# Second batch's statistics moved behind the first softplus inputs, and its factor rows taken from TensorE to a DRAM row

## The chip, the cores and the metric

The kernel runs on the 8 cores of one Trainium2 chip. Each core gets two of the 16 sequences and the same weights, and the cores exchange nothing. The metric is the device time of the slowest core, in microseconds (us).

## The reference, cut to what matters

```
xn   = layernorm(x)                                   # no scale, no shift
norm = xn * rsqrt(max(sum(xn*xn), 1e-12))             # each token to unit length
sim  = norm @ norm.T                                  # 2048 x 2048 per sequence
cnt  = softplus(sum(relu(sim), -1) @ W1 + b1)         # one number per token -> 1024 features
out  = x + concat(xn, cnt) @ W2
         + gelu(xn @ U1 @ V1 + fb1) @ U2 @ V2 + b2
```

Shapes per core: x is 2 x 2048 x 1024 in f32, W2 is 2048 x 1024, the rank of the feed-forward is 256, its width 4096. The matmuls run in bf16.

## The kernel before, in words

The program of each engine is written out by hand, and semaphores order them. A *batch* (b) is one of the core's two sequences. Its 2048 tokens are 16 tiles (i) of 128, in four token groups (t) of 512.

Stage 1, similarities (`sims`, L298). Each tile is normalised into `xntok`, transposed on TensorE (L280) into a PSUM bank `tb`, and copied by ScalarE (`transposed`, L720) into `xT`. Row i of the similarities takes the tiles 0 to i only (L317); the other half comes from symmetry. VectorE (`sim_row`, L543) takes relu, multiplies by the factor row `bc` (the inverse length r of each column's token, the same in all partitions) and sums along the row. For the mirrored half ScalarE scales each chunk by the row's own r (`below`, L764) into a ring of four tiles `scaled`, and GpSimd adds it up (`add_below`, L905) in `acc`, which lies in `cf`. An op of `below` waits until the chunk four before it was added.

Stage 2, projection (L329) to `pT`: ScalarE copies the PSUM banks (`projected`, L771) after the last op of `below`.

Stage 3, per token group: the hidden layer (`ffn`: L346, ScalarE's Gelu L872, L354), then the output (`out_group`): for the first two tiles the part of the tokens (L386), of the ranks (L393) and of the counters (L400), then the other two tiles one after another. The ranks wait for the copies of the rank sums, `qT` (L706 on VectorE, L875 on ScalarE); the counters wait for `cf`, the softplus (Exp and Ln on ScalarE, `soft_in` L591 to L595 and `soft_out` L600 on VectorE). In the first token group, TensorE also spreads the row sums over all partitions (`spread`, L338, at hidden chunks 8, 9, 12 and 13) into the two `tb` banks; `counters` (L582) on VectorE copies them to `bc`, and the third spread waits for the copy of the first.

The second batch is prepared inside stage 3 of the first: per token group VectorE takes the statistics of four tiles (`stats`, L476 to L478) and from them scale, offset and r (`column_math`, L509 to L525), then normalises the four tiles (`normalise`, L608); TensorE transposes them between the output matmuls of `out_group`. Their x goes twice through two buffer slots: once for the statistics, once for the normalisation. All these loads are issued by SyncE (`sync_program`), whose queue works in order: a load whose slot isn't free holds up everything behind it.

In the first batch `r_root(m)` on ScalarE gives the r of some tiles, `r_parts(m)` on GpSimd splits it into two bf16 parts, and TensorE (`r_rows`, L293) and ScalarE (`r_copy`, L752) make the row in `bc` of them. In the second batch `split2` (L530, L531), `r_rows(1, t)` after each output group, and `r_copy(1, t)` do it.

GpSimd also issues the loads of the weights (`load_u1` to `load_w2`, and V2) between its adds. Row 15 needs `normalise(15)` on ScalarE, which before stands behind `below(0, 11)`.

Of the kernel before, what the change touches and what calls it, by code (L numbers as in the profile page):

```python
# [74 lines left out]
def build_program():  # L75
# [12 lines left out]
    b2 = nc.dram_tensor("b2", [1, D], F32, kind="ExternalInput")  # L88
    idb = nc.dram_tensor("idb", [128, 128], BF16, kind="ExternalInput")
    out = nc.dram_tensor("out", [NB, SEQ, D], F32, kind="ExternalOutput")  # L90

# [72 lines left out]
    stat_done = [sem(f"stat_done{i}") for i in range(2)]  # L164
    r_split = [sem(f"r_split{i}") for i in range(2)]
    rb_full = sem("rb_full")
    rb_copied = sem("rb_copied")
# [60 lines left out]
    def sync_program(e):  # L228
        def tile_in(b, i, slot):
            e.dma_start(out=slots[slot], in_=x[b, i * 128:(i + 1) * 128, :]).then_inc(x_full[slot], 16)  # L230

        def residual(n):
            if n < 4:
                e.wait_ge(xn_full[0], 16)
            else:
                e.wait_ge(st_done[n % 4], 16 * (n // 4))
            tile_in(n // 16, n % 16, res_slot(n))

        for i in range(16):
            if i >= 12:  # L240
                e.wait_ge(xn_full[0], i - 12 + 1)
            tile_in(0, i, i % 12)
        for dst, src in ((w1c, W1), (b1c, b1), (fb1c, fb1)):
            e.dma_start(out=dst[:, :], in_=src[:, :]).then_inc(const_in, 16)
        e.dma_start(out=b2b[:, :], in_=b2bc).then_inc(b2_in, 16)
        for n in range(4):
            residual(n)
        for g in range(4):
            for j in range(4):
                if g == 0 and j < 2:  # L250
                    e.wait_ge(xn_full[0], 13 + j)
                elif j < 2:
                    e.wait_ge(xn_full[1], 4 * g - 2 + j + 1)
                else:
                    e.wait_ge(bn_done[1], 4 * g + j - 2 + 1)
                tile_in(1, 4 * g + j, j % 2)
            for j in range(4):
                if j < 2:
                    e.wait_ge(bn_done[1], 4 * g + j + 2 + 1)
                else:  # L260
                    e.wait_ge(xn_full[1], 4 * g + j - 2 + 1)
                tile_in(1, 4 * g + j, j % 2)
            for n in range(4 * g + 4, 4 * g + 8):
                residual(n)
        for n in range(20, 32):
            residual(n)
        for h in range(2):
            e.wait_ge(out_done, 63 + h)
            e.dma_start(out=out[1, 15 * 128:16 * 128, h * 512:(h + 1) * 512],
                        in_=slots[res_slot(31)][:, h * 512:(h + 1) * 512]).then_inc(last_stored, 16)  # L270
        e.wait_ge(last_stored, 32)

    def tensor_program(e):
# [85 lines left out]
        def ffn(b, t):  # L359
# [7 lines left out]
            for fc in range(32):  # L367
                if fc + LAG < 32:
                    hidden(b, t, fc + LAG)
                if fc == 0:  # L370
                    if 4 * b + t > 0:
                        e.wait_ge(qc_done[0], 4 * b + t)
                        e.wait_ge(qc_done[1], 4 * b + t)
                    e.wait_ge(rb_copied, NF + t if b == 0 else NF + 4)
                    if 4 * b + t == 0:
# [30 lines left out]
        def out_group(b, t):  # L406
# [14 lines left out]
            for i in (4 * t + 2, 4 * t + 3):  # L421
                for h in range(2):
# [3 lines left out]
                    if b == 0 and h == 0:  # L426
                        transposes(1, i)
            if b == 0:
                r_rows(1, t)

# [30 lines left out]
    def vector_program(e):  # L461
# [8 lines left out]
        def settle(ins):  # L470
            e.wait_ge(v_col, after(ins))
# [30 lines left out]
        def column_math(t):  # L502
# [16 lines left out]
            for it in range(3):  # L519
# [3 lines left out]
                                              op0=ADD, op1=MUL))  # L523
            invs, r = columns(nr[1], j0, j1, 0), columns(nr[1], j0, j1, 1)
            e.scalar_tensor_tensor(out=biasn[1][:, j0:j1], in0=mean, scalar=-1.0, in1=invs,  # L525
                                   op0=MUL, op1=MUL).then_inc(stat_done[1], 1)
            split2(r, rcol[:, j0:j1, 0], rcol[:, j0:j1, 1]).then_inc(r_split[1], 1)

        def split2(src, hi, lo):
            settle(e.tensor_copy(hi, src))  # L530
            return e.tensor_tensor(out=lo, in0=src, in1=hi, op=SUB)  # L531

        def sim_row(b, i):
            g = i // 4
            for k in range(g + 1):
                bank = bank_full(e, ("sim", b, i, k))
                w = 512 if k < g else (i % 4 + 1) * 128
                if k == g:
                    e.wait_ge(rb_copied, copied_for(b, i))
                n, _, before = CH[b, i, k]  # L540
# [5 lines left out]

        def copied_for(b, i):
            return NF + 4 if b == 1 else next(m for m, (_, j1) in enumerate(FACTORS) if i < j1) + 1

# [75 lines left out]
        for b in range(NB):  # L625
# [60 lines left out]
            whole_sums(b)  # L686
            if b == 0:
                for i in range(4):
                    stats(1, i, i % 2, loads_before(i, False))
                column_math(0)  # L690
            for k in range(4):
# [3 lines left out]
            for t in range(NT):  # L695
                for q in range(4):
                    soft_in(b, t, q)
                if b == 0:
                    if t > 0:
                        for i in range(4 * t, 4 * t + 4):  # L700
                            stats(1, i, i % 2, loads_before(i, False))
                        column_math(t)
                    normalise(4 * t)
                    normalise(4 * t + 1)
# [10 lines left out]
    def scalar_program(e):  # L715
# [73 lines left out]
        inv_root(1)  # L789
        normalise(1)  # L790
        inv_root(2)
        transposed(0, 0)
        normalise(2)
        inv_root(3)
        transposed(0, 1)
        normalise(3)
# [3 lines left out]
        normalise(4)  # L800
        transposed(0, 3)
        inv_root(5)
        r_copy(0, 0)
        normalise(5)
# [13 lines left out]
        transposed(0, 7)  # L818
        r_copy(0, 2)
        inv_root(9)  # L820
        normalise(9)
        below(0, 2)
        below(0, 3)
# [27 lines left out]
        below(0, 10)  # L851
        below(0, 11)
        transposed(0, 14)
        normalise(15)
        below(0, 12)
        transposed(0, 15)
# [5 lines left out]
        for b in range(NB):  # L862
            if b == 1:
                e.wait_ge(r_split[1], 4)
                for i in range(16):
                    below(1, i)
            for t in range(NT):
                projected(b, t)
            for t in range(NT):
# [10 lines left out]
                if b == 0:  # L880
                    for i in range(4 * t, 4 * t + 4):
                        transposed(1, i)
                    r_copy(1, t)

    def gpsimd_program(e):
# [40 lines left out]
        r_parts(2)  # L926
        add_below(0, 1)
        r_parts(3)
        add_below(0, 2)
        load_u1()  # L930
        add_below(0, 3)
        add_below(0, 4)
        load_v1(0)
        r_parts(4)
        add_below(0, 5)
        load_v1(1)
        load_v1(2)
        add_below(0, 6)
        load_v1(3)
        r_parts(5)  # L940
        add_below(0, 7)
        load_u2(0)
        add_below(0, 8)
        load_u2(1)
        add_below(0, 9)
        load_u2(2)
        load_u2(3)
        add_below(0, 10)
        load_w2(0)
        load_w2(1)  # L950
        add_below(0, 11)
        load_w2(2)
        load_w2(3)
        add_below(0, 12)
        load_w2(4)
        load_w2(5)
        add_below(0, 13)
        load_w2(6)
        load_w2(7)
        e.dma_start(out=v2sb[:, :].rearrange("p (c r) -> p c r", c=2), in_=v2v).then_inc(v2_in, 16)  # L960
        add_below(0, 14)
        add_below(0, 15)
# [71 lines left out]
```

## Time and profile before

| | |
|---|---|
| median of 3 runs | 680.14 us (679.66 to 680.6) |
| profiled execution | 679.74 us |
| span of its slowest core, core 2 | 678.2 us (all cores: 675.3 to 678.2) |
| TensorE matmuls busy | 640.4 us (94%) |
| ScalarE, VectorE, GpSimd busy | 382.1, 316.6, 187.7 us |
| TensorE in the chain that ended last | 84% |

How to read it: a matmul's busy time counts from its start to its modelled end, so the busy share says when TensorE had work, not how well it did it. The span runs from the first to the last instruction of the core. Views used are the slices of the page (each 1/40 of the span, 16.96 us), the timeline of an engine (start, duration, what it did, and in brackets the idle time before it and what ended it), and the page's list of DMA issues.

### The profile page before, as it was taken

Reading aid. Unit: us, or ns where it says so; the run is one execution under the profiler, and the core shown is the slowest. Engines: PE = TensorE matmul, PEld = TensorE weight load, DVE = VectorE, ACT = ScalarE, POOL = GpSimd, SP = SyncE. Lnnn points to the kernel's source line nnn. Section 1 sums busy time; section 2 is a strip of 40 time slices with the busy share of each in tenths; the row PEclk is TensorE's granted clock in tenths of the full one; section 3 lists DMA queues with packets and bytes.
Section 4 is the critical chain, followed back from the end, with each engine's and each line's share of the span. In section 5 each row is a group of like instructions: output and inputs, shape, how many; then the busy total and the mean of one; then the engine's idle time right before and its main releaser. Section 6 shows DMA issues by size and latency. Waiting matters only on the chain.

```text
span 678.2 us, 10538 instructions; the slowest of 8 cores (675.3 to 678.2 us)
## 1 busy us (share of the span) xinstructions
PE 640.4 (94%) x3217; PEld 307.0 (45%) x3280; DVE 316.6 (47%) x673; ACT 382.1 (56%) x550; POOL 187.7 (28%) x170
## 2 busy tenths in 40 slices
PE   1899899399999999999999999999999999999998
PEld 1555444144444444444445544444444444444443
DVE  4786377563375366428533434634351325136131
ACT  4987746176388257718842343478247608825750
POOL 1037994001500330051024666300240051024001
PEclk9999999699999999999999999999999999999999
DMA  8828999410543354145415000000240051024003
GB/s 239 288 41 136 148 249 173 130 63 31 187 158 124 109 203 125 63 163 179 156 65 184 1 1 0 2 1 1 92 157 1 0 187 63 1 93 156 1 1 123
DMA packets 25269, 69.42 MB, mean 102 GB/s; under 512 B 2688, under 2 KB 7808, under 8 KB 25216
## 3 DMA queue, kind: packets, MB, share of 16 engines
q1 hardware_dynamic: 12384, 43.02, 19.8%
q0 software_dynamic: 12688, 25.69, 15.7%
q8 instruction: 29, 0.48, 0.3%
q14 instruction: 24, 0.20, 0.1%
q10 hardware_dynamic: 144, 0.03, 0.0%
HBM read 61.40 MB, written 16.78 MB: 115 GB/s over the span
## 4 chain that ended last, share of the span: by engine, by line
PE 84%; DVE 4%; issue 4%; ACT 3%; DMA 3%; POOL 1%; ACTq 0%; DVEq 0%; SPq 0%; POOLq 0%
PE s L386 16%; PE s L400 16%; PE q L354 16%; PE s L346 15%; PE s L317 12%; PE s L393 4%; DMA stage<-x 3%; PE s L329 2%; PE tb L280 1%; DVE csum L558 1%; POOL cf L905 1%; ACT xT L720 1%; ACT scaled L764 1%; ACT xntok L746 1%; PE tb L338 1%
## 5 line engine op out<-in xcount | busy, mean ns | idle before, releaser
L872 ACT ACTIVATE hb<-s,fb1c 128x512 bf16<-128x512 f32 x256 | 172.3, 689 | 112.9 <-PE s L346 112.9
L354 PE MATMUL q<-hb,u2sb 128*128 128x512 bf16 x501 | 147.2, 381 | 0.6
L346 PE MATMUL s<-pT,v1sb 128*128 128x512 bf16 x502 | 147.0, 380 | 0.5
L317 PE MATMUL s<-xT 128*128 128x512 bf16 (+3 forms) x626 | 120.6, 350 | 4.5 <-ACT xT L720 3.3
L386 PE MATMUL s<-w2sb,xT 128*128 128x512 bf16 x502 | 116.2, 379 | 0.5
L400 PE MATMUL s<-w2sb,cf 128*128 128x512 bf16 x500 | 115.7, 379 | 0.6
L977 POOL DMA_DIRECT2D out<-stage x31 | 17.8, 574 | 353.0 <-DVE stage L617 346.5
L617 DVE TENSOR_TENSOR stage<-s,stage 128x512 f32<-128x512 f32 x64 | 42.0, 688 | 124.2 <-PE s L400 124.2
L968 POOL TENSOR_TENSOR stage<-stage,b2b 128x1024 f32<-128x1024 f32 x32 | 76.1, 2380 | 60.2 <-DMA stage<-x 41.8
L317 PEld LDWEIGHTS s<-xT 128*128 128x128 bf16 x640 | 60.2, 99 | 61.4 <-issue 5.1
L905 POOL TENSOR_TENSOR cf<-cf,scaled 128x512 f32<-128x512 f32 (+2 forms) x72 | 77.5, 1094 | 23.6 <-ACT scaled L764 23.1
L354 PEld LDWEIGHTS q<-hb,u2sb 128*128 128x128 bf16 x512 | 50.2, 98 | 61.3 <-issue 1.8
L400 PEld LDWEIGHTS s<-w2sb,cf 128*128 128x128 bf16 x512 | 50.1, 98 | 60.4
L346 PEld LDWEIGHTS s<-pT,v1sb 128*128 128x128 bf16 x512 | 50.1, 98 | 60.3 <-issue 1.1
L386 PEld LDWEIGHTS s<-w2sb,xT 128*128 128x128 bf16 x512 | 49.8, 98 | 58.5
L720 ACT COPY xT<-tb 128x1024 bf16<-128x1024 bf16 x32 | 31.7, 1002 | 57.2 <-PE tb L280 57.0
L600 DVE TENSOR_TENSOR cf<-cf,stage 128x1024 bf16<-128x1024 bf16 x32 | 22.2, 692 | 59.2 <-ACT cf L778 59.2
L764 ACT ACTIVATE scaled<-pT,nr 128x512 f32<-128x512 bf16 (+3 forms) x47 | 29.4, 644 | 33.5 <-DVE pT L543 22.6
L543 DVE SCALAR_TENSOR_TENSOR pT<-s,bc 128x512 bf16<-128x512 f32 (+3 forms) x52 | 30.6, 605 | 36.1 <-PE s L317 30.2
L778 ACT ACTIVATE cf<-stage 128x1024 bf16<-128x1024 f32 x32 | 33.8, 1057 | 2.9
L280 PE MATMUL tb<-identbf,xntok 128*128 128x128 bf16 x256 | 20.5, 230 | 15.3 <-ACT xntok L746 15.3
L591 DVE TENSOR_SCALAR stage<-bc,w1c,b1c 128x512 f32<-128x512 f32 x64 | 33.9, 572 | 0.0
(74 smaller groups left out, 464.4 us busy)
## 6 DMA issues: line engine op xcount, KB each, us to landing
stage<-x SPq DMA_DIRECT2D x80, 512.0 KB, 4.5
out<-stage POOLq DMA_DIRECT2D x31, 512.0 KB, 3.1
w2sb<-W POOLq DMA_DIRECT2D x8, 512.0 KB, 24.3
v1sb<-V POOLq DMA_DIRECT2D x4, 512.0 KB, 8.3
u2sb<-U POOLq DMA_DIRECT2D x4, 512.0 KB, 8.8
b2b<-b SPq DMA_DIRECT2D x1, 512.0 KB, 13.7
u1sb<-U POOLq DMA_DIRECT2D x1, 512.0 KB, 7.6
v2sb<-V POOLq DMA_DIRECT2D x1, 512.0 KB, 32.1
```

Of the source, the lines that this page charges most:

```text
L317: ins = e.matmul(sbank[bank][:, 0:w], own[:, dc * 512 + s_ * 128:dc * 512 + (s_ + 1) * 128], other[:, dc * 512:dc * 512 + w], start=(dc == ...
L346: ins = e.matmul(sbank[bank][:, :], v1sb[:, rc * 4096 + fc * 128:rc * 4096 + (fc + 1) * 128], pT[t][:, rc * 512:(rc + 1) * 512], start=(rc ...
L354: ins = e.matmul(qbank[rc][:, :], u2sb[:, fc * 256 + rc * 128:fc * 256 + (rc + 1) * 128], hbf[fc % 4][:, :], start=(fc == 0), stop=(fc == 31))
L386: e.matmul(sbank[bank][:, :], src[:, dc * 512 + s_ * 128:dc * 512 + (s_ + 1) * 128], w2sb[:, dc * 1024 + h * 512:dc * 1024 + h * 512 + 512 ...
L400: ins = e.matmul(sbank[bank][:, :], cf[:, dc * 512 + s_ * 128:dc * 512 + (s_ + 1) * 128], w2sb[:, (8 + dc) * 1024 + h * 512:(8 + dc) * 102 ...
L591: ins = e.tensor_scalar(out=z32[q][:, j * 512:(j + 1) * 512], in0=bc[:, t * 512:(t + 1) * 512], scalar1=w1c[:, dc:dc + 1], scalar2=b1c[:, ...
L617: e.tensor_tensor(out=dst, in0=sbank[bank][:, :], in1=dst, op=ADD).then_inc(out_done, 1)
L720: e.copy(dst[:, :, s_ * 128:(s_ + 1) * 128], tbf[bank].rearrange("p (c f) -> p c f", c=8)).then_inc(tb_free[bank], 1)
L764: e.activation(out=scaled[n % 4][:, 0:w], in_=simbuf[chunk % SIM_BUFS][:, 0:w], func=AFT.Copy, scale=nr[b][:, 16 + i:17 + i]).then_inc(sca ...
L872: e.activation(out=hbf[fc % 4][:, :], in_=sbank[bank][:, :], func=AFT.Gelu_apprx_tanh, bias=fb1c[:, fc:fc + 1]).then_inc(s_free[bank], 1)
L905: e.tensor_tensor(out=part, in0=part, in1=scaled[n % 4][:, 0:w], op=ADD).then_inc(acc_done, 1)
L968: e.tensor_tensor(out=slots[slot], in0=slots[slot], in1=b2b[:, :], op=ADD).then_inc(res_ready, 1)
```

## The change

Five edits.

1. In the first batch VectorE no longer takes the statistics of the second batch's tiles 0 to 3 ahead of `counters`. They now come after the four `soft_in` of token group 0, as they already did in the groups 1 to 3.
2. The factor rows of the second batch no longer go through TensorE and ScalarE. `split2`, `r_rows(1, t)`, `r_copy(1, t)` are gone. SyncE writes the 512 values of r of a token group from `nr` to a row in DRAM, waits for that, and loads the row into all partitions of `bc`. It does so between the second loads of tiles 4g+1 and 4g+2.
3. ScalarE's order in the first batch: `transposed(0, 0)` and `transposed(0, 1)` one place earlier, `r_copy(0, 0)` ahead of `inv_root(5)`, `below(0, 2)` ahead of `inv_root(9)`, and `below(0, 11)` behind `normalise(15)`.
4. GpSimd's order: U1 after row 1, `r_parts(4)` behind the add of row 5, `r_parts(5)` behind the adds of rows 7 and 8 (before: ahead of row 7), and the other weight loads spread otherwise over the rows.
5. Waits that follow from it: the hidden layer no longer waits for `r_copy(1, t)`, the second batch's `sim_row` waits for the loaded rows (`r_in`), and its `below` for the last `column_math`.

```diff
+    rrow = nc.dram_tensor("rrow", [4, 512], F32, kind="Internal")
...
+        def factor_row(g):
+            e.wait_ge(stat_done[1], g + 1)
+            e.dma_start(out=rrow[g, :].rearrange("(j p) -> p j", j=4),
+                        in_=nr[1][:, 16 + 4 * g:20 + 4 * g], allow_slow_non_contiguous=True).then_inc(r_out, 16)
+            e.wait_ge(r_out, 16 * (g + 1))
+            row, _ = bass.broadcast_tensor_aps(rrow[g:g + 1, :], bc[:, g * 512:(g + 1) * 512])
+            e.dma_start(out=bc[:, g * 512:(g + 1) * 512], in_=row).then_inc(r_in, 16)
...
             for j in range(4):
+                if j == 2:
+                    factor_row(g)
                 if j < 2:
                     e.wait_ge(bn_done[1], 4 * g + j + 2 + 1)
...
-                    e.wait_ge(rb_copied, NF + t if b == 0 else NF + 4)
+                    e.wait_ge(rb_copied, NF)
...
-            if b == 0:
-                r_rows(1, t)
...
-            split2(r, rcol[:, j0:j1, 0], rcol[:, j0:j1, 1]).then_inc(r_split[1], 1)
...
-                if k == g:
-                    e.wait_ge(rb_copied, copied_for(b, i))
+                if k == g and b == 0:
+                    e.wait_ge(rb_copied, copied_for(i))
+                elif k == g:
+                    e.wait_ge(r_in, 64)
...
-            if b == 0:
-                for i in range(4):
-                    stats(1, i, i % 2, loads_before(i, False))
-                column_math(0)
             for k in range(4):
                 counters(b, k)
...
                 if b == 0:
-                    if t > 0:
-                        for i in range(4 * t, 4 * t + 4):
-                            stats(1, i, i % 2, loads_before(i, False))
-                        column_math(t)
+                    for i in range(4 * t, 4 * t + 4):
+                        stats(1, i, i % 2, loads_before(i, False))
+                    column_math(t)
                     normalise(4 * t)
                     normalise(4 * t + 1)
...
         normalise(1)
+        transposed(0, 0)
         inv_root(2)
-        transposed(0, 0)
         normalise(2)
+        transposed(0, 1)
         inv_root(3)
-        transposed(0, 1)
...
         below(0, 10)
-        below(0, 11)
         transposed(0, 14)
         normalise(15)
+        below(0, 11)
         below(0, 12)
...
-                e.wait_ge(r_split[1], 4)
+                e.wait_ge(stat_done[1], 4)
...
-                    r_copy(1, t)
...
+        add_below(0, 7)
         load_v1(3)
+        add_below(0, 8)
         r_parts(5)
-        add_below(0, 7)
         load_u2(0)
-        add_below(0, 8)
         load_u2(1)
         add_below(0, 9)
```

The three places of which the prediction speaks, as the instructions stand on their engines. First VectorE in the first batch, from the row sums on (L558 to L578 of before are the whole sums, L582 is `counters`, L476 to L478 are `stats`). Before:

```order
L558 TENSOR_TENSOR csum<-csum,nr 128x16
L566 TENSOR_TENSOR bc<-identbf,csum 128x512 x4
L572 TENSOR_TENSOR bc<-bc,cf 128x512 x4
L575 CAST scaled<-bc 128x512 x4
L578 TENSOR_TENSOR scaled<-bc,scaled 128x512 x4
L476 BN_STATS bnout<-stage 128x6
L477 BN_STATS bnout<-stage 128x6
L478 BN_AGGR mv<-bnout 128x2
L476 BN_STATS bnout<-stage 128x6
```

Now:

```order
L566 TENSOR_TENSOR csum<-csum,nr 128x16
L574 TENSOR_TENSOR bc<-identbf,csum 128x512 x4
L580 TENSOR_TENSOR bc<-bc,cf 128x512 x4
L583 CAST scaled<-bc 128x512 x4
L586 TENSOR_TENSOR scaled<-bc,scaled 128x512 x4
L590 COPY bc<-tb 128x512 x4
L599 TENSOR_SCALAR stage<-bc,w1c,b1c 128x512 x2
L602 CAST stage<-stage 128x1024
L603 TENSOR_SCALAR stage<-stage 128x1024
```

The copies of the spread sums (L590) follow the whole sums directly; the 12 instructions of the statistics, and the 17 of `column_math` that are left, come after the twelve rows of the four `soft_in`.

Second, ScalarE from `below(0, 10)` on, in the first batch (L764 is `below`, L720 `transposed(0, 14)`, L746 `normalise(15)`). Before:

```order
L764 ACTIVATE scaled<-pT,nr 128x512 x2
L764 ACTIVATE scaled<-pT,nr 128x256
L764 ACTIVATE scaled<-pT,nr 128x512 x2
L764 ACTIVATE scaled<-pT,nr 128x384
L720 COPY xT<-tb 128x8x128
L746 ACTIVATE xntok<-stage,biasn,nr 128x1024
L764 ACTIVATE scaled<-hb,nr 128x512 x3
```

Now:

```order
L767 ACTIVATE scaled<-pT,nr 128x512 x2
L767 ACTIVATE scaled<-pT,nr 128x256
L723 COPY xT<-tb 128x8x128
L749 ACTIVATE xntok<-stage,biasn,nr 128x1024
L767 ACTIVATE scaled<-pT,nr 128x512 x2
L767 ACTIVATE scaled<-pT,nr 128x384
L767 ACTIVATE scaled<-hb,nr 128x512 x3
```

The three ops of `below(0, 11)` moved behind the normalisation of the last tile.

Third, SyncE from the load of the constants on. Before:

```order
L244 DMA fb1c<-fb 128x32
L245 DMA b2b<-b 128x1024
L230 DMA stage<-x 128x1024 x64
L269 DMA out<-stage 128x512 x2
L986 UNCONDITIONAL_BRANCH
```

Now:

```order
L255 DMA fb1c<-fb 128x32
L256 DMA b2b<-b 128x1024
L233 DMA stage<-x 128x1024 x10
L244 DMA rrow<-nr 128x4x1
L248 DMA bc<-rrow 128x512
L233 DMA stage<-x 128x1024 x12
L244 DMA rrow<-nr 128x4x1
L248 DMA bc<-rrow 128x512
```

Four times a write of 128x4 values and a load of the row stand between the loads of x. In the first token group they stand ahead of the second loads of tiles 2 and 3.

## Rows read from the trace of the kernel before

**Rows 1.** Page, part 2: granted TensorE clock in 40 slices, tenths of full.

```profile
PEclk9999999699999999999999999999999999999999
```

**Rows 2.** Timeline of TensorE, first batch.

```profile
77.89 0.61 PE L280 MATMUL tb<-identbf,xntok 128*128 128x128 bf16 x8 [2.09 <-ACT xntok L746]
...
99.47 7.07 PE L329 MATMUL s<-xT,u1sb 128*128 128x512 bf16 x31 [0.68 <-ACT pT L771]
106.37 1.89 PE L346 MATMUL s<-pT,v1sb 128*128 128x512 bf16 x8
...
115.00 0.59 PE L338 MATMUL tb<-scaled,onesb 128*128 128x512 bf16 x2
...
130.97 1.01 PE L338 MATMUL tb<-scaled,onesb 128*128 128x512 bf16 x2 [11.49 <-DVE bc L582]
...
149.39 7.07 PE L386 MATMUL s<-w2sb,xT 128*128 128x512 bf16 x31
...
157.19 1.89 PE L393 MATMUL s<-v2sb,hb 128*128 128x512 bf16 x8
...
165.83 1.89 PE L386 MATMUL s<-w2sb,xT 128*128 128x512 bf16 x8
...
182.26 0.61 PE L293 MATMUL q<-identbf,rs 128*128 128x128 bf16 x8
182.71 1.89 PE L346 MATMUL s<-pT,v1sb 128*128 128x512 bf16 x8
...
226.77 1.89 PE L386 MATMUL s<-w2sb,xT 128*128 128x512 bf16 x8
```

**Rows 3.** Timeline of VectorE, token group 0 of the first batch.

```profile
111.34 0.69 DVE L476 BATCH_NORM_STATS2 bnout<-stage 128x6 f32<-128x512 f32 x1
...
121.02 0.69 DVE L476 BATCH_NORM_STATS2 bnout<-stage 128x6 f32<-128x512 f32 x1 [6.60 <-DMA stage<-x]
...
135.26 0.99 DVE L591 TENSOR_SCALAR stage<-bc,w1c,b1c 128x512 f32<-128x512 f32 x2
...
145.29 1.53 DVE L608 TENSOR_SCALAR xntok<-stage,nr,biasn 128x1024 bf16<-128x1024 f32 x2
```

**Rows 4.** Timeline of TensorE, second batch: hidden layer of token group 0.

```profile
438.17 1.89 PE L346 MATMUL s<-pT,v1sb 128*128 128x512 bf16 x7
...
467.52 7.07 PE L386 MATMUL s<-w2sb,xT 128*128 128x512 bf16 x31
```

**Rows 5.** Timeline of VectorE, second batch: the first softplus input of token group 0.

```profile
453.72 0.99 DVE L591 TENSOR_SCALAR stage<-bc,w1c,b1c 128x512 f32<-128x512 f32 x2
```

**Rows 6.** Timeline of VectorE, token group 1 of the first batch.

```profile
195.54 0.69 DVE L476 BATCH_NORM_STATS2 bnout<-stage 128x6 f32<-128x512 f32 x1
...
209.86 0.16 DVE L525 SCALAR_TENSOR_TENSOR biasn<-mv,nr 128x4 f32<-128x4 f32 x1
...
211.91 0.68 DVE L706 CAST hb<-q 128x512 bf16<-128x512 f32 x1
```

**Rows 7.** Timeline of GpSimd, first batch.

```profile
60.30 0.18 POOL L890 CAST rs<-nr 128x4 bf16<-128x4 f32 x1 [3.81 <-ACT nr L739]
...
93.22 9.03 POOL L905 TENSOR_TENSOR cf<-cf,scaled 128x512 f32<-128x512 f32 x8
```

**Rows 8.** Timeline of ScalarE, first batch: last ops of `below`.

```profile
97.36 1.23 ACT L764 ACTIVATE scaled<-hb,nr 128x512 f32<-128x512 bf16 x2 [0.78 <-POOL cf L905]
```

**Rows 9.** List of DMA issues: KB each, median us from issue to landing.

```profile
stage<-x SPq DMA_DIRECT2D x80, 512.0 KB, 4.5
...
v2sb<-V POOLq DMA_DIRECT2D x1, 512.0 KB, 32.1
...
out<-stage SPq DMA_DIRECT2D x2, 256.0 KB, 2.1
...
w1c<-W SPq DMA_DIRECT2D x1, 4.0 KB, 9.2
```

**Rows 10.** Timeline of SyncE: time to issue a load.

```profile
22.68 1.05 SPq L245 DMA_DIRECT2D b2b<-b  x1
```

More of the change, by code:

```diff
@@ L165, in build_program @@
     r_split = [sem(f"r_split{i}") for i in range(2)]
+    r_out = sem("r_out")
+    r_in = sem("r_in")
     rb_full = sem("rb_full")
@@ L523, in column_math @@
                                               op0=ADD, op1=MUL))
-            invs, r = columns(nr[1], j0, j1, 0), columns(nr[1], j0, j1, 1)
+            invs = columns(nr[1], j0, j1, 0)
             e.scalar_tensor_tensor(out=biasn[1][:, j0:j1], in0=mean, scalar=-1.0, in1=invs,
                                    op0=MUL, op1=MUL).then_inc(stat_done[1], 1)
-            split2(r, rcol[:, j0:j1, 0], rcol[:, j0:j1, 1]).then_inc(r_split[1], 1)
-        def split2(src, hi, lo):
-            settle(e.tensor_copy(hi, src))
-            return e.tensor_tensor(out=lo, in0=src, in1=hi, op=SUB)
         def sim_row(b, i):
@@ L545, in sim_row, with copied_for @@
                                        accum_out=cpart[:, 4 * i + k:4 * i + k + 1]).then_inc(s_free[bank], 1)
-        def copied_for(b, i):
-            return NF + 4 if b == 1 else next(m for m, (_, j1) in enumerate(FACTORS) if i < j1) + 1
+        def copied_for(i):
+            return next(m for m, (_, j1) in enumerate(FACTORS) if i < j1) + 1
         def row_total(b, g):
@@ L801, in scalar_program @@
         transposed(0, 3)
+        r_copy(0, 0)
         inv_root(5)
-        r_copy(0, 0)
         normalise(5)
@@ L819, in scalar_program @@
         r_copy(0, 2)
+        below(0, 2)
         inv_root(9)
         normalise(9)
-        below(0, 2)
         below(0, 3)
@@ L927, in gpsimd_program @@
         add_below(0, 1)
+        load_u1()
         r_parts(3)
         add_below(0, 2)
-        load_u1()
         add_below(0, 3)
@@ L933, in gpsimd_program @@
         load_v1(0)
+        add_below(0, 5)
         r_parts(4)
-        add_below(0, 5)
         load_v1(1)
+        add_below(0, 6)
         load_v1(2)
-        add_below(0, 6)
+        add_below(0, 7)
         load_v1(3)
+        add_below(0, 8)
         r_parts(5)
-        add_below(0, 7)
         load_u2(0)
-        add_below(0, 8)
         load_u2(1)
@@ L946, in gpsimd_program @@
         load_u2(2)
+        add_below(0, 10)
         load_u2(3)
-        add_below(0, 10)
         load_w2(0)
+        add_below(0, 11)
         load_w2(1)
-        add_below(0, 11)
         load_w2(2)
+        add_below(0, 12)
         load_w2(3)
-        add_below(0, 12)
         load_w2(4)
+        add_below(0, 13)
         load_w2(5)
-        add_below(0, 13)
         load_w2(6)
         load_w2(7)
+        add_below(0, 14)
         e.dma_start(out=v2sb[:, :].rearrange("p (c r) -> p c r", c=2), in_=v2v).then_inc(v2_in, 16)
-        add_below(0, 14)
         add_below(0, 15)
```

## The prediction, as put on record before the run

> **What bounds the kernel now.** First the slices of the clock: TensorE runs at its upper level (2.4 GHz) in every slice but one, at about 17 x 7 us, the one from 119 to 136 us, where the mean is 0.6 [rows 1]. Then TensorE's timeline, looking only for idle time in brackets. After the start-up it has three idle times over 0.5 us in 678 us, all in the first batch: 2.09 us before the last transposes, 0.68 us in the projection, 11.49 us at the third spread [rows 2]. Everything else is TensorE at work, so a change pays only in these three places, in the low clock after the third, or by taking instructions off TensorE. A new wait of TensorE costs in full.
>
> The long one is VectorE's order. The third spread needs the bank whose copy (L582) stands behind the statistics of four tiles. These start at 111.34, wait 6.60 us for the load of tile 2 [rows 3], and end with `column_math`. The second batch has the order of the change, with no statistics in that place, and there the same hidden layer runs from 438.17 to 467.52, 29.35 us, without a break [rows 4].
>
> All terms are summed against the profiled execution: 679.74 us, of which the span is 678.2 and 1.54 lie around it. The median of the runs, 680.14, is 0.40 above.
>
> **1. The wait before the last transposes.** `normalise(15)` stands behind the three ops of `below(0, 11)`, which are paced by GpSimd. With the ops behind it, TensorE finds the tile in time: -2.09 us [rows 2].
>
> **2. Whether the projection keeps that.** It starts 2.09 us earlier, but its third group needs the copies to `pT`, and these follow the last op of `below`, which ends at 97.36 + 1.23 = 98.59 [rows 8] because GpSimd ends at 93.22 + 9.03 = 102.25 [rows 7]. So GpSimd must win more than 2.09 + 0.68 = 2.77 us. It waited 3.81 us at 60.30 for `r_root(5)` [rows 7], with the adds of rows 7 and 8 behind it, whose data ScalarE had ready some 4 us before. They now go first. I leave 0.6 us of that wait, because row 7's data come that late, and take 3.2 us; from there on GpSimd has one add or load after the other, the same ones in another order. That just covers the need: -0.68 us more. If GpSimd wins nothing, terms 1 and 2 are both lost: 0 to -2.77. `r_parts(5)`, now two adds later, comes close to the time when TensorE wants it; I count that, and the new order at the start (a few tenths on ScalarE, against a gap of similar size), as nothing. So the hidden layer starts at S = 106.37 - 2.77 = 103.6.
>
> **3. The hidden layer of token group 0.** Before 149.39 - 106.37 = 43.02 us [rows 2]; after as in the second batch, 29.35 [rows 4]: -13.67 us. That is 11.49 of idle time and 2.18 of low clock behind it. The spread needs the whole sums at S + 115.00 - 106.37 = 112.2 [rows 2]; they were ready at 111.34 [rows 3] even without GpSimd's gain. The weights land in time: V2 took 32.1 us [rows 9] from about 93, and is now wanted at S + 29.35 = 133.
>
> **4. The new wait.** What left VectorE's queue in one place now stands in front of something else: the first two normalisations, which TensorE transposes after the output's token part, and behind them the copy of the rank sums, for which the rank matmuls wait. VectorE's chain, from S: the first softplus input starts 453.72 - 438.17 = 15.55 later [rows 4, 5]; the four take 145.29 - 135.26 = 10.03 [rows 3]; from the start of the statistics to the copy took 211.91 - 195.54 = 16.37 in token group 1 [rows 6], whose order this is, less 0.4 for the two instructions of `split2`; the copy takes 0.68 [rows 6]. Together S + 42.3. TensorE without a wait would be there at S + 29.35 + (157.19 - 149.39 = 7.80) = S + 37.15 [rows 2, 4]. So it waits 5.15 us: **+5.15**. ScalarE's softplus runs during this, hidden. Bounds: the loads of tiles 2 and 3, each issued only when a slot has been read, land in 4.5 us [rows 9], and VectorE's waiting for them is in the 16.37. Were there none, the new wait would shrink by at most that 4.5, to 0.65 us; with the 6.60 us of token group 0 [rows 3] on top, it would be 11.75. I take token group 1, as the weights that were in flight then have landed.
>
> **5. The DRAM row in SyncE's queue.** SyncE now waits for `column_math`, writes, waits for the landing, issues the row's load and only then the second loads of tiles 2 and 3. VectorE must normalise both before it adds up the first output tile, which frees the PSUM bank that TensorE wants next. `column_math` ends at S + 25.6 + (209.86 + 0.16 - 195.54 = 14.5) = S + 40.1 [rows 6]. The write takes X; then 1.05 us each to issue the row and one load [rows 10], 4.5 to land [rows 9], 0.76 for a normalisation (half of 1.53 [rows 3]) and 0.7 for the addition: S + 48.2 + X. TensorE wants the bank at S + 42.3 + (165.83 - 157.19 = 8.64) = S + 50.9 [rows 2]. So it waits X - 2.7 us. The trace has no such write: 512 pieces of 4 bytes, 2 KB in all. Bounds: 2.1 us, the last stores to an idle queue, and 9.2 us, a load of 4 KB in 128 pieces behind sixteen loads of x [rows 9]. The queues are nearly idle here, so I take 4: **+1.3**, bounds 0 and +6.5. In token groups 1 to 3 the same chain starts at 210.0 [rows 6] and TensorE wants its bank at 226.77 [rows 2]: it hides any X up to about 8.7.
>
> The Trainium skill (DMA: Bandwidth & Descriptors, "Rules for kernel authors") says that a last dimension that isn't contiguous becomes one descriptor for each element, and advises to rearrange; that speaks against this write, and no run here shows it yet. The same page ("Anatomy of one DMA") puts a DMA at 2.0 us plus its bytes over 436 GB/s; by that X would be 2.0, an estimate, and term 5 would be 0.
>
> **6. Rows off TensorE.** `r_rows(1, t)` took 182.71 - 182.26 = 0.45 us of TensorE [rows 2], four times, with nothing beside it: -1.8 us. ScalarE's four copies were hidden by TensorE and are worth nothing. The row in `bc` is wanted in the second batch, over 20 us after its last write.
>
> **Sum.** -2.77 - 13.67 + 5.15 + 1.3 - 1.8 = -11.8 us: a span of 666.4, and 667.9 us; 668.3 from the median. I say **668.0 us**.
>
> **Rivals.**
>
> *The clock falls in the new wait.* The wait of 2.09 us left the clock high (the eight transposes after it took 0.61 us), the one of 11.49 did not (the spread after it took 1.01 instead of 0.59) [rows 2]. The new one, of 5.15 us with two transposes in it, lies between, nearer to the short one. A fall costs 2.18 us as in term 3, but takes away term 5's 1.3, because TensorE then arrives later: 669. For it: two short transposes are little work. Against it: it is under half of the long one. The Trainium skill (TensorE: Matmul & The Clock Gate, "Why this matters for your kernels") asks to avoid idle gaps between bursts of matmuls because the clock then falls back; by that rule it is this case.
>
> *The loads of tiles 2 and 3 stay as slow as in token group 0 before*: 6.60 us of wait [rows 3], part of which token group 1 has as well; taking half as new, +3.3, 671.3 us. Against it, V2 and the last W2 loads are no longer in flight.
>
> *GpSimd wins nothing*, through waits for ScalarE that I don't see: terms 1 and 2 gone, 670.7 us.
>
> *The write is slow, and the kernel slower than before.* Each us of X above 4 costs one in token group 0, and above 8.7 one more in each of the other three, as SyncE's queue stands still. The gain of 11.8 us is eaten when (X - 4) + 3 (X - 8.7) = 11.8, at X = 10.5. The 9.2 us of the small load [rows 9] come near to that; at X = 9.2 the kernel would take 674.7 us, and at 12 about 686. Against it, that load stood behind 8 MB of x.
>
> *The change doesn't do what it says*: the copy of the first spread would come late all the same. The second batch, with this order, shows no idle time there [rows 4]; I give this next to nothing.
>
> **How the numbers follow.** The forecast 0.60 (668.0, with X from 2 to 5 and the loads a little better or worse: 665.5 to 669.5); the fall of the clock 0.18 (669); slow loads 0.07 (671.3); GpSimd 0.08 (670.7); a slow write 0.06, a third of it slower than before; the last 0.01. A range of 665 to 673 leaves out the slow write and a few mixtures. A measurement of this kernel can tell about 0.2% from no change. Only the slow write reaches that zone or beyond: faster 0.96, same 0.015, slower 0.025.
>
> **What would show it.** TensorE: no idle time at the last transposes, the projection or the third spread, the first hidden layer 29.35 us long; idle time of about 5 us in all around the transposes of the second batch's tiles 0 and 1, ended by VectorE's normalisation and copy, and about 1 us at the next output tile, ended by VectorE's addition; no L293 of the second batch. VectorE: waits for the x of tiles 2 and 3 before the second pair of normalisations. SyncE's write landing about 4 us after its issue. I am wrong if the idle time at the spread is still there, if the new wait exceeds 11 us, if token groups 1 to 3 show idle time of TensorE, or if the write takes over 9 us.

## The result, and the profile after

The changed kernel took 736.38 us (median of four runs, 733.89 to 737.68), the kernel before 679.90 beside it: a ratio of 1.0825, 95% interval 1.0795 to 1.0854. It is 8.2% slower; 668.0 us, in a range of 665 to 673, was forecast. The profiled execution took 736.29 us, with a span of 734.7 on the slowest core (5).

The granted clock comes first, in 40 slices as in [rows 1]:

```profile
PEclk9999999876999699959997899999999999999999
```

The one dip before is gone, and four others have come, in slices of 18.4 us: from 128 to 184 us, and in three places after that. TensorE's waits, with the line numbers of the changed kernel (total us, times, the longest), name their place:

```profile
PE s L399 <- DVE stage L625: 58.1, 4, 18.1
PE tb L293 <- ACT xntok L749: 14.9, 5, 11.2
PE tb L293 <- DVE xntok L616: 4.6, 1, 4.6
```

The second row lies in the start-up. The first is new: four waits of 14.5 us on average, as many as the token groups. TensorE's timeline (start us, duration us; in brackets the idle time before and what ended it):

```profile
75.80 13.33 PE L330 MATMUL s<-xT 128*128 128x512 bf16 x63
88.97 13.98 PE L342 MATMUL s<-xT,u1sb 128*128 128x512 bf16 x64
102.78 1.46 PE L359 MATMUL s<-pT,v1sb 128*128 128x512 bf16 x6
...
132.14 7.07 PE L399 MATMUL s<-w2sb,xT 128*128 128x512 bf16 x32
143.84 1.86 PE L293 MATMUL tb<-identbf,xntok 128*128 128x128 bf16 x16 [4.63 <-DVE xntok L616]
...
174.01 3.57 PE L399 MATMUL s<-w2sb,xT 128*128 128x512 bf16 x8 [18.14 <-DVE stage L625]
177.37 1.06 PE L406 MATMUL s<-v2sb,hb 128*128 128x512 bf16 x2
178.23 2.47 PE L413 MATMUL s<-w2sb,cf 128*128 128x512 bf16 x8
...
249.83 3.57 PE L399 MATMUL s<-w2sb,xT 128*128 128x512 bf16 x8 [12.53 <-DVE stage L625]
...
327.64 3.57 PE L399 MATMUL s<-w2sb,xT 128*128 128x512 bf16 x8 [14.88 <-DVE stage L625]
...
403.50 3.57 PE L399 MATMUL s<-w2sb,xT 128*128 128x512 bf16 x8 [12.58 <-DVE stage L625]
```

Up to 143 us this is the forecast, row by row: the idle times of [rows 2] before the last transposes, in the projection and at the third spread are gone. After that it isn't. An addition to the output tile (L625) is waited for 18.14 us, and the matmuls behind it run at the lower level: 3.57 us for eight instead of the 1.89 of [rows 2]. Why the addition is late, VectorE's and SyncE's timelines say:

```profile
171.22 0.81 DVE L616 TENSOR_SCALAR xntok<-stage,nr,biasn 128x1024 bf16<-128x1024 f32 x1 [23.90 <-DMA stage<-x]
```
```profile
142.67 0.38 SPq L244 DMA_DIRECT2D rrow<-nr  x1
163.76 0.33 SPq L248 DMA_DIRECT2D bc<-rrow  x1
164.18 15.25 SPq L233 DMA_DIRECT2D stage<-x  x3
```

VectorE stands 23.90 us at the normalisation of tile 2, for an x that SyncE could issue only at 164.18, because it waited from 142.67 to 163.76 for the write of the row: X = 21.1 us. In the other three token groups X is 18.6, 21.1 and 17.4 us, and SyncE's waits on this core are 76.5 us in all:

```profile
SPq L246 <- DMA rrow<-nr: 76.5, 4, 20.7
```

The windows of that stretch (length; busy time of PE, PEld, DVE, ACT, POOL; clock; DMA share; GB/s) show what the DMA engines did meanwhile:

```profile
143.00:146.00 3.00, 2.16 (x18) 1.91 (x19) 3.00 (x5) 2.35 (x4) 0.00 (x0) 0.50 0.08 1
146.00:150.00 4.00, 4.00 (x14) 1.55 (x13) 1.32 (x3) 0.87 (x1) 0.00 (x0) 0.67 0.00 0
150.00:154.00 4.00, 4.00 (x21) 1.79 (x19) 0.00 (x0) 0.00 (x0) 0.00 (x0) 1.00 0.00 0
...
158.00:162.00 4.00, 0.00 (x0) 0.00 (x0) 0.00 (x0) 0.00 (x0) 0.00 (x0) 0.61 0.00 0
```

Nothing, from 146 us on. Their share is 0.08 until 146 and then 0.00: as far as this share tells, the pieces have left within 4 us, and SyncE waits some 17 us more for the word that they have arrived.

SyncE's wait is not the whole of it. On the cores 0, 2 and 7 the same write is confirmed much sooner, X is 8.1 to 11.2 us, and SyncE issues the loads of x some 11 us earlier; yet TensorE waits as long there (17.56, 17.64 and 17.89 us in token group 0). The rows of core 0, SyncE, VectorE, and a window with DMA share and GB/s at its end:

```profile
141.69 0.39 SPq L244 DMA_DIRECT2D rrow<-nr  x1
152.85 0.33 SPq L248 DMA_DIRECT2D bc<-rrow  x1
169.29 0.81 DVE L616 TENSOR_SCALAR xntok<-stage,nr,biasn 128x1024 bf16<-128x1024 f32 x1 [22.96 <-DMA stage<-x]
158.00:162.00 4.00, 0.00 (x0) 0.00 (x0) 0.00 (x0) 0.00 (x0) 0.00 (x0) 0.50 0.05 6
```

The loads of x that stand right behind the row's load move almost nothing until 162 us, and the first of them is used 16.4 us after the row's load was issued, where core 5 needs 7.5. From the issue of the write to this use it is 27 to 29 us on all eight cores. So behind such a write x comes late, whether SyncE waits or the loads themselves are held up.

### The profile page after: what moved, and what is told of

Its sections match the earlier page's. It is cut to its first block, busy times and chain, and to the rows that moved or that the text cites. A ratio compares the mean times of both kernels' runs of the same rounds, so it can differ in the third digit from the quotient of the medians.

```text
span 734.7 us, 10521 instructions; the slowest of 8 cores (727.2 to 734.7 us)
## 1 busy us (share of the span) xinstructions
PE 652.9 (89%) x3248; PEld 308.1 (42%) x3248; DVE 315.2 (43%) x665; ACT 381.2 (52%) x546; POOL 189.7 (26%) x170
## 4 chain that ended last, share of the span: by engine, by line
PE 64%; DMA 19%; DVE 10%; issue 5%; ACT 1%; SPq 1%; DVEq 1%; ACTq 0%
PE s L330 15%; PE s L399 12%; PE s L413 11%; DMA rrow<-nr 11%; PE s L359 9%; PE q L367 8%; DMA stage<-x 8%; PE s L342 4%; PE s L406 3%; DVE stage L602 3%; DVE stage L599 2%; DVE bnout L487 1%; DVE bnout L488 1%; PE tb L293 1%; ACT xT L723 1%
## 5 line engine op out<-in xcount | busy, mean ns | idle before, releaser
L399 PE MATMUL s<-w2sb,xT 128*128 128x512 bf16 x512 | 123.8, 394 | 58.1 <-DVE stage L625 58.1
L330 PE MATMUL s<-xT 128*128 128x512 bf16 (+3 forms) x640 | 122.4, 352 | 1.0 <-ACT xT L723 0.6
L413 PE MATMUL s<-w2sb,cf 128*128 128x512 bf16 x512 | 118.6, 382 | 0.0
L625 DVE TENSOR_TENSOR stage<-s,stage 128x512 f32<-128x512 f32 x64 | 42.0, 688 | 123.1 <-PE s L413 123.1
L907 POOL TENSOR_TENSOR cf<-cf,scaled 128x512 f32<-128x512 f32 (+2 forms) x72 | 79.3, 1118 | 25.4 <-ACT scaled L767 24.7
L616 DVE TENSOR_SCALAR xntok<-stage,nr,biasn 128x1024 bf16<-128x1024 f32 x16 | 12.6, 812 | 73.3 <-DMA stage<-x 72.6
L406 PE MATMUL s<-v2sb,hb 128*128 128x512 bf16 x128 | 37.6, 409 | 0.0
```

Of the source, the lines that this page charges most:

```text
L330: ins = e.matmul(sbank[bank][:, 0:w], own[:, dc * 512 + s_ * 128:dc * 512 + (s_ + 1) * 128], other[:, dc * 512:dc * 512 + w], start=(dc == ...
L399: e.matmul(sbank[bank][:, :], src[:, dc * 512 + s_ * 128:dc * 512 + (s_ + 1) * 128], w2sb[:, dc * 1024 + h * 512:dc * 1024 + h * 512 + 512 ...
L406: e.matmul(sbank[bank][:, :], qT[:, rc * 512 + s_ * 128:rc * 512 + (s_ + 1) * 128], v2sb[:, rc * 1024 + h * 512:rc * 1024 + h * 512 + 512] ...
L413: ins = e.matmul(sbank[bank][:, :], cf[:, dc * 512 + s_ * 128:dc * 512 + (s_ + 1) * 128], w2sb[:, (8 + dc) * 1024 + h * 512:(8 + dc) * 102 ...
L625: e.tensor_tensor(out=dst, in0=sbank[bank][:, :], in1=dst, op=ADD).then_inc(out_done, 1)
L907: e.tensor_tensor(out=part, in0=part, in1=scaled[n % 4][:, 0:w], op=ADD).then_inc(acc_done, 1)
```

## The experiments

Two theories at first. **Queue:** a slow write costs because SyncE's loads of x stand behind it. **Disturbance:** it slows other transfers too, wherever it stands. Then: what makes it slow?

**1. The row behind the loads.** In `sync_program`:

```diff
-                if j == 2:
-                    factor_row(g)
...
                 tile_in(1, 4 * g + j, j % 2)
+            factor_row(g)
```

> The same write and load of the factor row, but behind the second loads of tiles 2 and 3 in SyncE's queue. Queue theory: the write is slow (about 20 us from issue to landing), and it costs time only because the second loads of x stand behind SyncE's wait for it. Then the four idle times before the additions (18.1, 12.5, 14.9, 12.6 us) and the low clock behind them are gone; what stays is the wait of 4.6 us before the transposes of group 0 and a low clock behind it. In the changed kernel the rank matmuls of group 0 start at 145.5; from there the kernel before took 678.2 - 157.19 = 521.0, less 4 x 0.45 for the rows: a span of about 664.7 plus some 2 us of low clock, 668 us. Disturbance theory: a write in 512 pieces holds up the DMA queues themselves, so loads of x near it land late wherever it stands: idle times of 5 us and more before the additions stay, over 690 us.

692.05 us, a ratio of 1.0181 (1.0150 to 1.0211). The write is as slow as before (75.9 us in four waits), but TensorE waits only 14.2 us for additions, in two token groups. So what stands behind the write is most of the loss, and not all of it; whether it is late by SyncE's wait or because the loads themselves are held up, this run can't tell, and the cores 0, 2 and 7 of the change show the second. VectorE's rows for tiles 2 and 3 of token group 0:

```profile
160.24 0.81 DVE L615 TENSOR_SCALAR xntok<-stage,nr,biasn 128x1024 bf16<-128x1024 f32 x1 [8.18 <-DMA stage<-x]
165.99 0.81 DVE L615 TENSOR_SCALAR xntok<-stage,nr,biasn 128x1024 bf16<-128x1024 f32 x1 [4.93 <-DMA stage<-x]
```

The last loads of x were issued just before the write at 149.55, and the second is used at 165.99: loads that are in flight with this write come late as well.

**2. No row at all.** The rows go back to TensorE and ScalarE (`split2`, `r_rows(1, t)`, `r_copy(1, t)` restored, `factor_row` taken out); late statistics and new orders stay.

> The DRAM row undone (TensorE's and ScalarE's rows and split2 back), late statistics and the new orders of ScalarE and GpSimd kept. Queue theory and disturbance theory: all of the loss comes with the row, so this runs as the first experiment is expected to, plus 4 x 0.45 us of TensorE: 670 us, with idle time of TensorE only in front of the transposes of group 0 (about 5 us). Rival: the late statistics or the new orders hold part of the loss: above 680 us, with idle time elsewhere.

673.10 us, a ratio of 0.9891 (0.9875 to 0.9907). Without the row the rest of the change is a gain. The one idle time left is the new wait:

```profile
146.89 1.86 PE L280 MATMUL tb<-identbf,xntok 128*128 128x128 bf16 x16 [5.04 <-DVE xntok L608]
```

It is 3 us above what I expected. In this run, and in the other three on the same chip (experiments 1, 3 and the first of 4), the clock also fell between about 81 and 95 us, with TensorE busy (the window from 85 to 90 below, with 21 matmuls at a clock of 0.81; experiment 9 has 25 there, at 1.00). That moved S, the start of the hidden layer, to 105.4. It is one die alone: the cores 4 to 7 have 1.00 in that window, and the median of their spans is 667.1 us, against 670.3 on the cores 0 to 3. The later runs, on other chips, don't show it, and its cause stays open.

```profile
85.00:90.00 5.00, 5.00 (x21) 2.08 (x20) 1.85 (x6) 1.84 (x3) 4.99 (x7) 0.81 1.09 272
```

**3. 128 pieces of 16 bytes.**

```diff
-            e.dma_start(out=rrow[g, :].rearrange("(j p) -> p j", j=4),
-                        in_=nr[1][:, 16 + 4 * g:20 + 4 * g], allow_slow_non_contiguous=True).then_inc(r_out, 16)
+            e.dma_start(out=rrow[g, :].rearrange("(p j) -> p j", j=4),
+                        in_=nr[1][:, 16 + 4 * g:20 + 4 * g]).then_inc(r_out, 16)
```

> The row's write in 128 pieces of 16 bytes instead of 512 of 4 bytes, to the same 2 KB (the row then holds the factors in another order, so the second batch's similarities are weighted wrongly). Piece theory: the landing grows with the number of pieces, so SyncE waits about 21 x 128 / 512 = 5.3 us instead of 17 to 21; idle time before the additions about 2 us in group 0 and none later, some 670 us. Fixed theory: any such write to DRAM takes about 20 us to be confirmed, whatever its pieces: SyncE waits 17 to 21 us, 736 us.

673.67 us; SyncE waits 10.0 us in four waits, TensorE 3.10 at an addition, in token group 0 alone.

**4. 512 pieces, 512, 64 and 32 bytes apart**; the edit for 512 (the other two have 16 and 8 in place of 128):

```diff
-    rrow = nc.dram_tensor("rrow", [4, 512], F32, kind="Internal")
+    rrow = nc.dram_tensor("rrow", [4, 512, 128], F32, kind="Internal")
...
-            e.dma_start(out=rrow[g, :].rearrange("(j p) -> p j", j=4),
+            e.dma_start(out=rrow[g, :, 0].rearrange("(j p) -> p j", j=4),
...
-            row, _ = bass.broadcast_tensor_aps(rrow[g:g + 1, :], bc[:, g * 512:(g + 1) * 512])
+            row, _ = bass.broadcast_tensor_aps(b2[0:1, 0:512], bc[:, g * 512:(g + 1) * 512])
```

> The write in 512 pieces of 4 bytes as in the change, but each 512 bytes from the next in DRAM (the row that is loaded back is one of the bias, so the second batch's similarities are weighted wrongly; the load has the same size). Neighbour theory: pieces are slow because many fall into the same 512 bytes of DRAM and wait for each other; apart they land in some 3 to 5 us, and the time is near 670 us. Single-piece theory: each piece costs the same wherever it lies; SyncE waits 17 to 21 us again, 736 us.

> As the run with 512 pieces set 512 bytes apart, but 64 bytes apart (wrong factors in the second batch again, since the row is loaded from b2): does a piece have to be alone in 512 bytes to be quick? If only pieces in the same 64 bytes disturb each other, SyncE waits some 2 us at each of the four writes, 8 in all, and the time is 671; if pieces in the same 512 bytes do, it waits some 10 to 20 us each, 40 to 80 in all, and the time is over 700.

> As the run with 512 pieces 64 bytes apart, but 32 bytes apart (the row is loaded from b2, so wrong factors in the second batch). If two pieces in the same 64 bytes already disturb each other, SyncE waits clearly more than the 7.9 us in all of 64 and of 512 bytes apart, by the size of the effect 12 or more; if it takes many neighbours, 8 again and a time of some 669 to 671.

The profiled executions took 671.35, 668.94 and 668.80 us. SyncE's waits for the write, of the first and the last:

```profile
SPq L246 <- DMA rrow<-nr: 7.9, 4, 2.2
```
```profile
SPq L246 <- DMA rrow<-nr: 8.3, 4, 2.5
```

So 512 pieces of 4 bytes in one write to DRAM are confirmed in some 2 us when they lie 32 bytes apart or more; side by side they take 17 to 21 on the slowest core. The number of pieces isn't the cause, nor their size alone. 4-byte pieces 8 or 16 bytes apart weren't tried.

**5. 256 pieces of 8 bytes, side by side.**

```diff
-            e.dma_start(out=rrow[g, :].rearrange("(j p) -> p j", j=4),
-                        in_=nr[1][:, 16 + 4 * g:20 + 4 * g], allow_slow_non_contiguous=True).then_inc(r_out, 16)
+            e.dma_start(out=rrow[g, :].rearrange("(h p q) -> p h q", h=2, q=2),
+                        in_=nr[1][:, 16 + 4 * g:20 + 4 * g].rearrange("p (h q) -> p h q", h=2)).then_inc(r_out, 16)
```

> As the change with its row in the same place of SyncE's queue, but written as 256 adjacent pieces of 8 bytes (two factors of a partition side by side; the second batch's factors are permuted). If the write's time grows with the number of adjacent pieces, 512 giving some 19 us and 128 some 2.5 to 5.5, SyncE waits some 9 to 11 us at each write, 35 to 45 in all. If only pieces as small as 4 bytes are slow, it waits 2 to 4 us each, under 16 in all.

Between the two:

```profile
SPq L246 <- DMA rrow<-nr: 21.7, 4, 6.9
```

SyncE waits 21.7 us in all, 5.4 a write, and the kernel takes 693.54 us, with four waits for additions of 17.1 us in all. The write is not slow by the number of neighbours in a straight line (9 to 11 was expected for that), and it isn't a matter of 4 bytes alone. The loads behind this write were late as well: that of the row landed after 7.9 us (5.5 in the change), and TensorE waits 5.47, 2.47, 4.14 and 5.03 us, where term 5's chain gives 2.2 us for an X of 4.9 in token group 0, and nothing in the others for 3.9, 7.3 and 7.3.

**6. The same pieces to SBUF**, in four transfers of 128:

```diff
-            e.dma_start(out=rrow[g, :].rearrange("(j p) -> p j", j=4),
-                        in_=nr[1][:, 16 + 4 * g:20 + 4 * g], allow_slow_non_contiguous=True).then_inc(r_out, 16)
...
+            for j in range(4):
+                c = 512 * g + 128 * j
+                e.dma_start(out=bc[0:1, c:c + 128], in_=nr[1][:, 16 + 4 * g + j:17 + 4 * g + j]).then_inc(r_out, 16)
...
```

> As the runs with pieces set apart, but the 512 pieces of 4 bytes go side by side into one partition of the chip's own SBUF (partition 0 of bc), in four transfers of 128, and not to DRAM; the row is loaded from b2, so wrong factors in the second batch. If adjacent small writes are slow whatever they write to, SyncE waits some 17 to 21 us each, 70 to 80 in all, and the time is over 720. If DRAM is what makes them slow, it waits 2 to 4 us each, 8 to 16 in all, and the time is 668 to 673.

669.27 us; SyncE waits 5.7 us in all after the last issue:

```profile
SPq L246 <- DMA bc<-nr: 5.7, 4, 1.4
```

Side by side in SBUF the pieces are quick. The slow thing, as far as these runs go, is small neighbouring writes to DRAM. The same four transfers to DRAM weren't tried, so this run doesn't part the destination from the split into four. All eight cores write at about the same time (from 140.8 to 142.7 us in the change), and no run has one core alone: whether a core's own pieces hold it up, or those of the others too, stays open.

**7. The row behind the loads, 32 bytes apart** (experiments 1 and 4 together).

> As the run with the row's write behind the second loads of tiles 2 and 3, but with the 512 pieces 32 bytes apart (row loaded from b2, so wrong factors in the second batch). If it was the slow write that held up the loads in flight there (8.18 and 4.93 us of VectorE's waiting for x, then 7.20 of TensorE's), those waits are gone or under 1 us at the output tiles, and the time is 667 to 671. If it was the load of the row, or the place in the queue, TensorE still waits some 7 us in two of the groups and the time is over 685.

669.07 us. The waits of experiment 1 at the additions are gone; VectorE waits 1.8 us in all for these loads, where it was 24.6. The disturbance of the loads belongs to the slow write. SyncE waits 20.6 us for the four writes here, right behind two loads of 512 KB each, and no addition is waited for.

**8. The new orders alone.**

> This is the kernel before with nothing but the changed orders of ScalarE and GpSimd: the statistics stay early and the second batch's factor rows stay on TensorE. My theory (terms 1 and 2 of the prediction: 2.09 us of wait ahead of the last transposes and 0.68 us in the projection are all that these orders can give) expects 677.4 us, a ratio of 0.996. The rival, that the orders are as bad a choice as the row, expects over 680.

677.97 us, a ratio of 0.9962 (0.9951 to 0.9973); the kernel before, beside it, took 680.72. In TensorE's timeline the last transposes and the projection have no idle time over 0.5 us any more, and the hidden layer starts at 103.28 us; the third spread still waits, 12.12 us.

**9. Two tiles' statistics ahead of the counters' copies**, on the kernel of experiment 2:

```diff
+            if b == 0:
+                for i in range(2):
+                    stats(1, i, i % 2, loads_before(i, False))
             for k in range(4):
                 counters(b, k)
...
-                    for i in range(4 * t, 4 * t + 4):
+                    for i in range(4 * t + (2 if t == 0 else 0), 4 * t + 4):
                         stats(1, i, i % 2, loads_before(i, False))
```

> This is the changed kernel without the DRAM row (as in the run without it, 673.1 us), and the second batch's statistics of tiles 0 and 1 stand ahead of the copies of the spread counters on VectorE, where it idles 5.07 us in the run without the row and the two need 3.0. Their slots come free then, and the loads of tiles 2 and 3 start some 40 us earlier. My theory, that the 5.04 us ahead of the second batch's first transposes are the late chain of statistics and columns on VectorE, and that the lower clock after them costs some 2 us more, expects 666 us. The rival, that the two statistics push the copies of the counters and with them the first hidden layer back by their 3.0 us, expects 670 or more.

663.08 us, a ratio of 0.9744 (0.9726 to 0.9762). The new wait is gone, and TensorE has no idle time over 0.3 us after the start-up. It is less than the expected 666, as the clock doesn't fall in the projection here: S is 103.3.

**10. All together**: the change with 16-byte pieces behind the loads, and the statistics of experiment 9. VectorE reads the row with a step of four:

```diff
+                dst, src, row = simbuf[n % SIM_BUFS][:, 0:w], sbank[bank][:, 0:w], bc[:, k * 512:k * 512 + w]
+                if b == 1:
+                    dst, src = [v.rearrange("q (j p) -> q j p", p=128) for v in (dst, src)]
+                    row = bc[:, k * 512:(k + 1) * 512].rearrange("q (p j) -> q j p", j=4)[:, 0:w // 128, :]
...
```

> This computes all of the reference: the change with its DRAM row, but the row goes out as 128 pieces of 16 bytes (a partition's four factors stand side by side in DRAM, and VectorE reads the row with a step of four when it scales the second batch's similarities), it is issued behind the second loads of tiles 2 and 3, and the statistics of tiles 0 and 1 stand ahead of the counters' copies. If the whole loss is the 512 small pieces and the queue behind them, and the new wait is the late statistics, this keeps the 1.8 us of rows taken off TensorE as well: 664 us. If reading the row with a step of 16 bytes slows VectorE in the second batch's similarities, where TensorE waits for its banks, it comes out over 668.

661.19 us, a ratio of 0.9715 (0.9695 to 0.9736): the fastest here, faster than both kernels. The clock and the place of the new wait, in TensorE's timeline:

```profile
PEclk9999999999999999999999999999999999999999
```
```profile
132.82 7.07 PE L398 MATMUL s<-w2sb,xT 128*128 128x512 bf16 x32
139.73 1.06 PE L292 MATMUL tb<-identbf,xntok 128*128 128x128 bf16 x16
```

Against experiment 9 it has the row off TensorE: 1.89 us, and term 6 said 1.8.

The late statistics alone undone, with the row kept, wasn't tried: the row's load would write into a part of `bc` that `counters` still uses.

## Why the prediction was wrong

**Term 5 failed: the write, and what it does to the loads behind it.** X was taken as 4 us, between 2.1 and 9.2; it is 17.4 to 21.1 on the slowest core. The upper bound was a load of 128 pieces, which says nothing on 512 neighbouring 4-byte writes to DRAM. The rival of the slow write came true, at 0.06, and so the kernel is slower. On the slowest core its chain gives TensorE's wait, X - 2.7 = 18.4 in token group 0, and 18.14 was measured. That it fits so well is in part luck: VectorE's first addition ends 1.8 us later than the chain says, and TensorE comes 2.2 us later, most of it by the low clock behind the new wait. With the X of 2.9 us in the run with 32 bytes (143.80 to 146.70 in SyncE's timeline) the chain gives 0.2, and no such wait was seen.

On other cores the chain's next step failed too, the 4.5 us that x was given to land: on core 0 X is 11.2, which makes 8.5 us of waiting, and 17.56 was measured. Write and loads together take about the same on every core: from the issue of the write to the use of x in token group 0 the prediction has 4 + 2 x 1.05 + 4.5 = 10.6 us, the run with 32 bytes 8.9 to 10.2, and the change 27 to 29. It is this whole stretch that the prediction had too short, and it put all of its doubt on X.

Put into the prediction's own price, the four X of the slowest core give 668.0 + 17.1 + 9.9 + 12.4 + 8.7 = 716.1 us. Two things make up the other 20. Token groups 1 to 3 hide less than 8.7 us: the waits of 12.53, 14.88 and 12.58 leave 6.1, 6.2 and 4.8 hidden, 9.0 us more in all. And after each of the four waits the lower clock costs more: from 174.01 to 180.53, 6.5 us for 18 matmuls that take 3.9 in the run with 32 bytes; 2.3 to 2.6 each, 9.8 in all. That is 734.9, of 736.3 measured; the rest is about what the lower clock behind the new wait costs (2.3 us, below) less what the waits of term 4 and of token group 0 fall short of their forecasts (0.5 and 0.3).

The Trainium skill (DMA: Bandwidth & Descriptors, "Specifications") says that transfers under 512 bytes are done by reading, changing and writing back. No run here shows the reading, and by size alone this doesn't explain the loss: 4-byte pieces 32 bytes apart fall under it as well and are confirmed in about 2 us. The same page's 2.0 us plus bytes, which the prediction weighed and which the page gives as a fit for transfers that GpSimd issues, is near what the pieces apart take (8.3 us in four waits), and far from the 17.4 to 21.1 us of the pieces side by side.

**Terms 1 to 3 were right.** No idle time at the last transposes, the projection or the third spread; S is 102.78, forecast 103.6; the hidden layer is 132.14 - 102.78 = 29.36 us long, forecast 29.35. Experiment 8 has terms 1 and 2 alone: a ratio of 0.9962 is 2.6 us, forecast 2.77.

**Term 4 was right in size**, 4.63 us in the change, 5.04 without the row and 5.2 to 5.7 with pieces apart; 5.15 was forecast (its terms add up to S + 42.23, not 42.3, which makes 5.08). **But the rival of the clock held as well**: the 16 transposes behind it take 1.86 us, and 1.06 in experiment 10, and the eight rank matmuls that follow 3.46 instead of the 1.89 of [rows 2]. In the run with 32 bytes it is the same:

```profile
144.97 1.86 PE L293 MATMUL tb<-identbf,xntok 128*128 128x128 bf16 x16 [5.74 <-DVE xntok L616]
146.63 3.44 PE L406 MATMUL s<-v2sb,hb 128*128 128x512 bf16 x8
```

That costs 2.3 us; 2.18 was forecast. So of the forecast's cases two rivals came together, the slow write and the clock.

**With a quick write the sum holds.** Terms 1 to 4 and 6 and 2.3 us for the clock make -10.8: 668.9 us from the profiled execution. The four runs with pieces apart or in SBUF and S at 102.8 to 103.6 took 668.80 to 669.27. Experiment 10 takes the new wait and its clock out of that: 668.8 - 5.7 - 2.3 = 660.8, measured 661.2.

## What to carry to other kernels

Look at how the pieces of a small DRAM write lie to each other, not only at its bytes: arranged so that each piece is 16 bytes or stands 32 bytes from the next, the same 2 KB cost SyncE 2 to 5 us instead of 8 to 21. A wait for a landing in a queue that other engines' loads go through costs whatever stands behind it, in every round, so put the loads first and the write after them. And read more than the slowest core: on others the same loss stands at another wait. And when the trace has no row like the operation that is added, let the range go as far as the point where the result changes sign, and don't stop at the nearest row that looks alike.

## What the runs showed of the hardware that wasn't expected

- A write of 512 pieces of 4 bytes that lie side by side in DRAM is confirmed after 17.4 to 21.1 us on the slowest core and after 8.1 to 11.2 on the cores 0, 2 and 7, while in token group 0 the slowest core's DMA engines have a busy share of 0.00 for most of that time. 256 of 8 bytes take 5.4 us, 128 of 16 bytes 2.5, 512 that are 32, 64 or 512 bytes apart 2.0 to 2.1 (the waits of SyncE on the slowest core over four, all in the same place of its queue; by this measure the 4-byte pieces side by side take 19.1). To SBUF, side by side, 1.4 after the last issue.
- Such a write also holds up other loads: those issued behind it, on core 0 of the change with 6 GB/s moved from 158 to 162 us, and those issued before it, with 8.18 and 4.93 us of waiting for x in experiment 1 and 1.16 and 0.61 with the pieces apart.
- A wait of 4.63 us was followed by the lower level in the next matmuls (clock 0.50, that is 1.2 GHz, in the window from 143 to 146 us), while one of 2.09 us left the clock high [rows 2].
